# Interleaving the two moment chains of VectorE in the feed-forward pass of a graph network

## What was changed

VectorE's work in the pass is cut into small functions, one block or one link of a moment chain each, and listed in a new order. The moments of `take` and of `centre` get scratch tiles of their own and their links alternate. Waits between the steps of `centre` name the block needed rather than the whole set of four. In the list `scale` stands last and `add_ffn` first; the lags are as before. GpSimd's two power operations swap places. TensorE, ScalarE and the transfers are untouched.

```diff
-        bn = sb("bn", [P, 2, J, 6])
-        tmpm = sb("tmpm", [P, 3, J])
+        bn, bnc = sb("bn", [P, J, 6]), sb("bnc", [P, J, 6])
+        tmpt, tmpc = sb("tmpt", [P, 3, J]), sb("tmpc", [P, 3, J])
...
-            run_steps(pool, NG, [(1, rsqrt2), (0, rsqrt1), (6, add_rows)])
+            run_steps(pool, NG, [(0, rsqrt1), (1, rsqrt2), (6, add_rows)])
...
+            def summed(j):
+                def one(st):
+                    s = st.slot
+                    if j == 0:
+                        need(v, y2_ready, st.m - 3)
+                    c = cc.at(st.m * K_CENTRE, J + j)
+                    c.sync(j + 1)
+                    c.put(v.scalar_tensor_tensor(Y[:, s, j], X[:, s, j], r1[:, s, j:j + 1], Z[:, s, j], ALU.mult, ALU.add))
+                return one
+            def spread(j):
+                def one(st):
+                    c = cc.at(st.m * K_CENTRE, 2 * J + j)
+                    c.sync(J + j + 1)
+                    c.put(v.bn_stats(bnc[:, j], Y[:, st.slot, j]))
+                return one
+            def squares(chain, steps, before, tmp):
+                def one(st):
+                    c = chain.at(st.m * steps, before + 5)
+                    c.sync()
+                    c.put(v.scalar_tensor_tensor(tmp[:, 2], tmp[:, 1], P / 4.0, tmp[:, 2], ALU.mult, ALU.add))
+                return one
...
+            def scale(j):
+                def one(st):
+                    s, p = st.slot, st.slot % 2
+                    if j == 0:
+                        v.wait_ge(r2_in, st.m + 1)
+                        need(v, tr_done, st.m - 1)
+                    c = cs.at(st.m * K_SCALE, j)
                     c.put(v.tensor_scalar(HN[:, p, j], Y[:, s, j], mu[:, s, j:j + 1], r2[:, s, j:j + 1], ALU.subtract, ALU.mult))
+                return one
...
-            run_steps(v, NG, [(2, scale), (5, add_ffn), (1, centre), (0, take)])
+            run_steps(v, NG, [(5, add_ffn), (1, centre(0)), (1, centre(1)), (1, centre(2)), (1, centre(3)), (1, summed(0)), (1, summed(1)), (1, summed(2)), (1, summed(3)),
+                              (0, take(0)), (1, spread(0)), (0, take(1)), (1, spread(1)), (0, take(2)), (1, spread(2)), (0, take(3)), (1, spread(3)),
+                              (0, row_sums), (1, sum_sums), (0, row_middle), (1, sum_middle), (0, row_squares), (1, sum_squares),
+                              (0, row_variance), (1, sum_variance), (2, scale(0)), (2, scale(1)), (2, scale(2)), (2, scale(3))])
```

More of the change, by code:

```diff
@@ L1684, in _ @@
             ct, cc, cs = (Chain(v, x) for x in (take_steps, centre_steps, scale_steps))
[L1686 to L1700, removed]
-                    c.put(v.tensor_scalar(X[:, s, j], X[:, s, j], mean[:, s, j:j + 1], 0.0, ALU.subtract, ALU.max))
-                c.sync()
-                need(v, y2_ready, st.m - 3)
-                for j in range(J):
-                    c.put(v.scalar_tensor_tensor(Y[:, s, j], X[:, s, j], r1[:, s, j:j + 1], Z[:, s, j], ALU.mult, ALU.add))
[L1706 to L1717, removed]
-                    c.put(v.tensor_scalar(HN[:, p, j], Y[:, s, j], mu[:, s, j:j + 1], r2[:, s, j:j + 1], ALU.subtract, ALU.mult))
+            def take(j):
+                def one(st):
+                    if j == 0:
+                        v.wait_ge(rows_in[st.slot], 32 * (st.k + 1))
+                        need(v, take_steps, st.m * K_TAKE)
+                    c = ct.at(st.m * K_TAKE, j)
+                    c.put(v.bn_stats(bn[:, j], X[:, st.slot, j]))
+                return one
@@ new lines, in centre @@
+            def centre(j):
+                def one(st):
+                    s = st.slot
+                    if j == 0:
+                        v.wait_ge(r1_in, st.m + 1)
+                    c = cc.at(st.m * K_CENTRE, j)
+                    c.put(v.tensor_scalar(X[:, s, j], X[:, s, j], mean[:, s, j:j + 1], 0.0, ALU.subtract, ALU.max))
+                return one
+            def summed(j):
+                def one(st):
+                    s = st.slot
+                    if j == 0:
+                        need(v, y2_ready, st.m - 3)
+                    c = cc.at(st.m * K_CENTRE, J + j)
+                    c.sync(j + 1)
+                    c.put(v.scalar_tensor_tensor(Y[:, s, j], X[:, s, j], r1[:, s, j:j + 1], Z[:, s, j], ALU.mult, ALU.add))
+                return one
@@ new lines, in spread, with sums, one @@
+            def spread(j):
[4 more added lines that the diff above has]
+                return one
+            def sums(chain, steps, before, bn, tmp):
+                def one(st):
+                    c = chain.at(st.m * steps, before)
+                    c.sync()
+                    c.put(v.tensor_tensor(tmp[:, 0], bn[:, :, 1], bn[:, :, 4], ALU.add))
+                    c.put(v.tensor_tensor(tmp[:, 1], bn[:, :, 1], bn[:, :, 4], ALU.subtract))
+                    c.put(v.tensor_tensor(tmp[:, 2], bn[:, :, 2], bn[:, :, 5], ALU.add))
+                return one
@@ new lines, in middle, with one @@
+            def middle(chain, steps, before, to, tmp):
+                def one(st):
+                    c = chain.at(st.m * steps, before + 3)
+                    c.sync()
+                    c.put(v.tensor_scalar(to[:, st.slot], tmp[:, 0], 0.5, None, ALU.mult))
+                    c.put(v.tensor_tensor(tmp[:, 1], tmp[:, 1], tmp[:, 1], ALU.mult))
+                return one
+            def squares(chain, steps, before, tmp):
+                def one(st):
+                    c = chain.at(st.m * steps, before + 5)
+                    c.sync()
+                    c.put(v.scalar_tensor_tensor(tmp[:, 2], tmp[:, 1], P / 4.0, tmp[:, 2], ALU.mult, ALU.add))
+                return one
@@ new lines, in variance, with one @@
+            def variance(chain, steps, before, to, tmp):
+                def one(st):
+                    c = chain.at(st.m * steps, before + 6)
+                    c.sync()
+                    c.put(v.tensor_scalar(to[:, st.slot], tmp[:, 2], 1.0 / P, EPS, ALU.mult, ALU.add))
+                    assert c.n == steps
+                return one
+            def scale(j):
+                def one(st):
+                    s, p = st.slot, st.slot % 2
+                    if j == 0:
+                        v.wait_ge(r2_in, st.m + 1)
+                        need(v, tr_done, st.m - 1)
+                    c = cs.at(st.m * K_SCALE, j)
+                    c.put(v.tensor_scalar(HN[:, p, j], Y[:, s, j], mu[:, s, j:j + 1], r2[:, s, j:j + 1], ALU.subtract, ALU.mult))
+                return one
@@ L1720, in add_ffn @@
+            row_sums, row_middle = sums(ct, K_TAKE, J, bn, tmpt), middle(ct, K_TAKE, J, mean, tmpt)
+            row_squares, row_variance = squares(ct, K_TAKE, J, tmpt), variance(ct, K_TAKE, J, vpe, tmpt)
+            sum_sums, sum_middle = sums(cc, K_CENTRE, 3 * J, bnc, tmpc), middle(cc, K_CENTRE, 3 * J, mu, tmpc)
+            sum_squares, sum_variance = squares(cc, K_CENTRE, 3 * J, tmpc), variance(cc, K_CENTRE, 3 * J, vu, tmpc)
             def add_ffn(st):
```

## The program it belongs to

```python
h  = maximum(layernorm(res), 0)          # the input x of the layer
y  = h + z
h2 = layernorm(y) * ln2_g + ln2_b
ffn = gelu(h2 @ ffn_w1.T + ffn_b1) @ ffn_w2.T + ffn_b2   # 128 -> 512 -> 128
y2 = y + ffn
g  = mean(y2, axis=0)                    # feeds a small gate afterwards
```

## The kernel as it stood

| what | value |
|---|---|
| median of 3 runs | 6293.73 us (6283.09 to 6300.99) |
| profiled execution, own time / span | 6296.68 us / 6294.9 us |
| TensorE busy | 5222.4 us (83%) |
| VectorE busy | 5191.7 us (82%) |
| ScalarE busy | 3432.4 us (55%) |
| GpSimd busy | 3334.7 us (53%) |
| granted TensorE clock, mean | 0.886 |

### Its profile

One profiled execution on the slowest core, in us unless ns is written; L12 is line 12 of the kernel. 1 busy time (PEld: TensorE's weight loads), 2 busy tenths in 40 slices (PEclk: granted clock), 3 DMA queues, 4 the chain that ended last, 5 costly groups with the idle time before them and its releaser, 6 DMA issues. The chain is left out here.

```text
span 6294.9 us, 122405 instructions
## 1 busy us (share of the span) xinstructions
PE 5222.4 (83%) x24185; PEld 3430.6 (54%) x24185; DVE 5191.7 (82%) x22411; ACT 3432.4 (55%) x8453; POOL 3334.7 (53%) x3183
## 2 busy tenths in 40 slices
PE   4999979999996999999478888886999999999400
PEld 2555556666665888888356666663444444444200
DVE  5999957777775888888688888877999999999676
ACT  3666656666663333333199999993455544554200
POOL 1222277777772777777567777763444444444200
PEclk8999989999997888888688888898999999999755
DMA  6999966766663444444233333322222222222599
GB/s 208 357 363 359 366 187 215 214 207 208 207 210 105 144 144 142 142 143 145 78 83 89 89 89 88 88 71 88 95 95 98 97 95 95 98 97 95 218 402 392
DMA packets 781616, 1055.16 MB, mean 168 GB/s; under 512 B 230869, under 2 KB 387196, under 8 KB 781260
## 3 DMA queue, kind: packets, MB, share of 16 engines
q1 hardware_dynamic: 670956, 835.86, 39.5%
q0 software_dynamic: 82080, 164.62, 9.2%
q10 hardware_dynamic: 28224, 51.39, 2.1%
HBM read 494.48 MB, written 573.46 MB: 170 GB/s over the span
## 5 line engine op out<-in xcount | busy, mean ns | idle before, releaser
L1745 PE MATMUL f_pH<-f_hT,F1T 128*128 128x512 f32 x1568 | 706.4, 593 | 0.0
L1751 PE MATMUL f_pF<-f_GT,F2T 128*128 128x512 f32 x1568 | 705.4, 592 | 0.0
L1666 POOL TENSOR_TENSOR f_r<-f_vu,half 128x4 f32<-128x4 f32 x196 | 199.6, 1018 | 792.5 <-DVE f_vu L95 792.5
L507 ACT ACTIVATE g_signs<-g_pF,g_FB 128x392 f32<-128x392 f32 x784 | 454.0, 586 | 273.9 <-PE g_pF L469 269.9
L1778 ACT ACTIVATE f_GT<-f_pH,fb 128x512 f32<-128x512 f32 x784 | 538.8, 687 | 100.7 <-PE f_pH L1745 98.5
L225 POOL DMA_INDIRECT e_XX<-tab_x,e_IB x392 | 418.6, 1068 | 170.4 <-issue 130.5
L2293 POOL TENSOR_TENSOR rstd<-vpe,half 128x4 f32<-128x4 f32 x196 | 205.2, 1047 | 570.6 <-DVE vpe L95 570.6
L225 POOL DMA_INDIRECT g_XS<-tab_xx,g_IB x392 | 405.3, 1034 | 155.0 <-issue 121.9
L1270 POOL DMA_INDIRECT tab_z<-e_O,e_OB x392 | 406.8, 1038 | 149.5 <-issue 146.4
L849 POOL DMA_INDIRECT tab_x<-g_O,g_OB x392 | 405.1, 1034 | 144.7 <-issue 143.2
L225 POOL DMA_INDIRECT g_XD<-tab_xx,g_IB x392 | 411.6, 1050 | 124.0 <-issue 121.6
(11 more groups left out here) (476 smaller groups left out, 16109.0 us busy)
## 6 DMA issues: line engine op xcount, KB each, us to landing
tab_xx<-X SPq DMA_DIRECT2D x196, 512.0 KB, 4.7
tab_st<-g_ST SPq DMA_DIRECT2D x196, 272.0 KB, 3.1
X<-in_x SPq DMA_DIRECT2D x196, 256.0 KB, 4.6
tab_h<-H1N SPq DMA_DIRECT2D x196, 256.0 KB, 4.5
tab_x<-X SPq DMA_DIRECT2D x196, 256.0 KB, 4.7
tab_z<-g_zero SPq DMA_DIRECT2D x98, 512.0 KB
f_X<-tab_x SPq DMA_DIRECT2D x196, 256.0 KB, 2.7
f_Z<-tab_z SPq DMA_DIRECT2D x196, 256.0 KB, 2.9
```

What stands on the lines that cost most here:

```text
L507: act.activation(signs[:, i], pF[0:EP, 0:T], ACT.Sign, bias=FB[:, st.wslot, t, 2 + i:3 + i], scale=-1.0, accum_out=raw[:, st.slot, t, i:i ...
L1745: nc.tensor.matmul(pH[c][:, :], k.F1T[:, c], hT[:, st.slot % 2], start=True, stop=True).then_inc(up_done, 1)
L1751: last = nc.tensor.matmul(pF[:, :], k.F2T[:, c], GT[:, st.slot % 2, c], start=c == 0, stop=c == 3)
```

## A guess before measuring

A closed ring through TensorE and VectorE was taken to bound each step at 11.5 us, 3.5 us more than now: 690 us over 196 steps, plus part of 100 us for the clock, giving 7050 us, range 6920 to 7280 us.

## Timing with the edit

The edit cost 11.5% of the run time.

| what | before | after |
|---|---|---|
| median | 6297.14 us (6283.09 to 6300.99, 4 runs) | 7015.27 us (7012.83 to 7023.83, 4 runs) |
| span of the profiled execution | 6294.9 us | 7014.9 us |
| TensorE / VectorE busy | 83% / 82% | 77% / 70% |
| longest subtraction of 128x128 on VectorE | 923 ns | 286 ns |

The ratio is 1.115 with a 95% interval of 1.1137 to 1.1163. The feed-forward pass now takes 11.80 us a step (the subtraction instructions of the 196 groups run from 4289.0 to 6589.5 us), where it took 8.14 us (4286.3 to 5873.4 us): 3.66 us times 196 is 717 us, and the measured difference is 718 us. So all of it lies in this pass.

The account below looks back on a forecast made before the run.

Parts of the forecast that it names:

- The ring: Feed-forward pass: scale, transposes, `up`, back-transposes, sum, rest of VectorE's step close within one step; 11.5 us per step, 690 us more.
- TensorE would idle about 3 us a step: Feed-forward pass: `down` fits into VectorE's part, leaving TensorE idle about 3 us in each step.
- TensorE's part of the ring: Transposes, `up` and back-transposes on TensorE: 4.47 us, plus about 0.2 us for a handoff.
- VectorE's part: VectorE's work per feed-forward step after interleaving takes out latency: near 6.8 us, from a step of 7.95 us.
- The moments: VectorE's moment chains: gaps between dependent links shrink, estimated at 0.6 us a step.
- all other waits: VectorE's waits besides the moments, in the feed-forward step: estimated to shrink by 0.2 us.
- the subtraction: VectorE's long subtraction of 1.51 us in the feed-forward step: may fall by about 0.4 us.
- The step before: VectorE's feed-forward step before the change, from one set of HN to the next: 7.95 us.
- The clock: TensorE's granted clock below 1.00 stretches its 4.47 us; at 0.9, 0.5 us a step, 100 us more, part taken.
- The side remark on what the interleaving could win: Feed-forward pass, had the order stayed: TensorE would be the limit, at most 4% of the pass, about 70 us, won.

## Looking back

### Why the kernel became slower, and where the forecast was off

**The main cause.** The change moved VectorE's `scale` from the head of its list to the end, behind the feed-forward sum. TensorE's list has the back-transposes that feed the sum last, behind the transposes that need `scale`'s output. With both lists in force each step is a closed ring through both engines: 4.71 us from HN to the sum in TensorE's part (transposes, `up`, back-transposes, handoffs) and 6.35 us in VectorE, one after the other. At full clock that is 11.06 us; with the falls of the clock a step went from 8.14 to 11.80 us on average, and the kernel from 6297.14 to 7015.27 us. Four kernels show it. Moving `scale` to the end in the old kernel and nothing else gave 7353.76 us. Putting it back at the head in the changed kernel, with GpSimd's two powers in their old order, gave 6290.39 us. Leaving VectorE as changed but letting TensorE do the back-transposes ahead of the transposes of HN, with ScalarE's list to match, gave 6218.75 us. Filling TensorE's pause in the changed kernel with three matmuls whose result nobody uses left the ring closed and kept the clock at 1.00: 6862.25 us. That GpSimd's two powers swapped places is not the cause: the first of these kernels keeps their old order and is slow, the third has the new one and is fast.

**The ring, its direction and its structure.** The forecast read from the two lists that the sum waits for the back-transposes, that these stand behind the transposes that wait for `scale`, and that `scale` stands behind the sum, all within one step, and expected a step of 11.5 us at full clock. The ring is there; its step is 11.05 us where the clock stays full and 11.02 us on average with the pause filled. That TensorE would idle about 3 us a step held too, with 3.0 to 3.2 us measured. The mechanism was right; three sizes were off.

**TensorE's part of the ring** (transposes, `up`, back-transposes), forecast at 4.47 us and 0.2 us of handoff, measured 4.71 us. It held.

**VectorE's part, mis-sized.** The forecast had "near 6.8 us of VectorE work"; it measured 6.35 us. The term that failed is what the change removes. The moments gave what was estimated, 0.6 us: 1.82 us for the two chains before and 1.24 us after. For all other waits the forecast took off 0.2 us; but the two sets of statistics, alternating, run without the gap of a separate set (1.82 us before, 1.55 after), and forming `y` takes 1.05 us in place of 1.17 until the next operation starts. And the subtraction, forecast to fall by 0.4 us, went from 1.55 to 0.78 us. Rows of the kernel before, VectorE's and then GpSimd's:

```profile
5001.37 0.87 DVE L1708 BATCH_NORM_STATS2 f_bn<-f_Y 128x6 f32<-128x128 f32 x4
5002.28 0.17 DVE L85 TENSOR_TENSOR f_tmpm<-f_bn 128x4 f32<-128x4 f32 x1
...
5003.20 0.87 DVE L1692 BATCH_NORM_STATS2 f_bn<-f_X 128x6 f32<-128x128 f32 x4
...
5004.11 0.17 DVE L85 TENSOR_TENSOR f_tmpm<-f_bn 128x4 f32<-128x4 f32 x1
```

```profile
5006.19 1.28 POOL L1676 TENSOR_TENSOR f_total<-f_total,f_O 128x512 f32<-128x512 f32 x1
```

A block of the subtraction took up to 923 ns before and at most 286 ns now. In the old kernel it started at 5006.63 us, while GpSimd added rows (5006.19 to 5007.47 us); in the ring GpSimd adds rows in VectorE's idle time (5004.11 to 5005.38 us in the kernel after). The new order does this and not the interleaving: with `scale` moved in the old kernel and nothing else, a block took at most 289 ns. The instructions of the subtraction in the kernel before and then in that one (duration in ns: shortest, median, longest):

```profile
L1701 DVE TENSOR_SCALAR f_X<-f_X,f_mean x784: 270/275/923, 4286.3 to 5873.4; 128x128 f32<-128x128 f32 x196
```

```profile
L1701 DVE TENSOR_SCALAR f_X<-f_X,f_mean x784: 277/280/289, 4279.3 to 6922.7; 128x128 f32<-128x128 f32 x196
```

The Trainium skill ("SBUF — State Buffer", section "Who interferes with whom") says that an operation of this kind (`tensor_scalar`) can run in a mode that uses a pair of ports shared with GpSimd, and that whichever of the two engines issues first then holds the pair for its whole instruction while the other is blocked. The trace agrees, with GpSimd's start ahead of the subtraction's and the longest block of 923 ns beside a median of 275 ns. The error of 0.45 us a step is 88 us too much.

**The step before, mis-sized.** The forecast counted the loss against a step of 7.95 us, read between two writes of HN. Over the whole pass it was 8.14 us, because some steps took VectorE longer: in 44 of 192 it waited 0.40 us ahead of HN, and the write of HN behind such a wait took 2.06 us in place of 1.12 us in this row of the kernel before:

```profile
5021.39 2.06 DVE L1718 TENSOR_SCALAR f_HN<-f_Y,f_mu,f_r 128x128 f32<-128x128 f32 x4 [0.40 <-issue]
```

These 0.19 us a step charged some 37 us too much. With the 88 us this is why the ring at full clock, forecast at 690 us more, measured 565 us (6862.25 less 6297.14).

**The clock, mis-sized the other way.** The forecast put "100 us more" beside a clock of 0.9 and took part of it, some 66 us (7050 less 6293.73 and 690). Granted clock was 0.93 in the pass, and it cost more than its mean suggests: 153 us, the difference between the kernel with the pause filled (6862.25 us, clock 1.00) and the changed one. The dips fall on `up`, which lies in the ring, and not on `down`, which does not: `up` ran 862.3 us against 705.4 us. A mean clock spread over both halves of TensorE's work misses that. The Trainium skill ("TensorE: Matmul & The Clock Gate", section "HAM oscillation — how this bites in real kernels") tells of a matmul kernel whose wait for data in each turn of its loop sends TensorE back to its lower clock every time. The trace agrees in kind, with 0.52 in the middle of `up` after a pause of 3.09 us and 1.00 once the pause is 0.6 us, but not in how often: here a part of the steps kept the full clock. The ring was put 125 us too high and the clock 87 us too low. That these nearly cancel, so that 7050 us stood close to 7015.27 us, is luck; that the time fell into the range is not, since the ring was read rightly.

**The side remark on what the interleaving could win, wrong as stated.** The forecast said that, had the order stayed, "TensorE would then be the limit", with about 70 us to be won. With the interleaving kept and `scale` back at the head the gain was nil, ratio 0.9995 (0.9985 to 1.0004). The step that failed is that interleaving only shortens VectorE's step. It also delays the variance that `scale` needs to the very end of the step, and GpSimd's power of 1.02 us, which had run while VectorE did the other chain, comes to stand in front of `scale`: 1.17 us of waiting a step, about as much as the interleaving saves in moments, statistics and `y` (0.58, 0.27 and 0.12 us). The rest nearly cancels: against the kernel before, HN blocks are longer (466 ns against 397) and subtraction blocks shorter (328 ns against 393); in the ring they took about 341 and 280. That the lengths of HN, too, come from GpSimd's work beside it is read from the rows only and was not tested by itself. So `scale` at the end has its reason, since there it waits for no power, and it wants TensorE's order changed along with it: then about 75 us were won, and TensorE was busy for all of the 1480 us from 4300 to 5780.

### What to carry to other kernels

A list of stages in program order on one engine is half of a dependency; before moving a stage, walk from it through every other engine's list back to the same engine, and count over how many steps the walk goes. If it closes within one step, the step costs the sum of the engines' parts (here 4.71 and 6.35 us) and not the longer one. If two engines fill a stage and their busy shares fall together after a change, look for two waits that happen once a step and point at each other. Interleaving two chains ends both late: ask who was using the result of the one that used to end first.

### What the runs showed of the hardware

- The clock of TensorE falls after pauses that are short: with 3.0 to 3.2 us of idle time in each step of 11 to 13 us it fell in some steps and not in others (the pause of 3.02 us before 5003.28 us left `up` at 3.60 us, the next one, 3.09 us, brought 5.30 us). The length of the pause does not tell the two apart: one of 3.20 us, before 5027.20 us, left `up` at 3.60 us. If each stretched `up` costs 1.70 us, the 156.9 us of extra busy time (862.3 less 705.4) are an estimated 92 of the 196 steps.
- Filling that pause with matmuls whose result nobody reads made the kernel 153 us faster (6862.25 us against 7015.27), at a granted clock of 1.00 in place of 0.93.
- Links of a chain of 128x4 operations on VectorE start 0.19 us apart where each waits for the one before it, and 0.07 us apart where they are independent; two chains link by link took 1.24 us for 14 operations in place of 1.82 us.
